# A block's scale product: from one four-pass product to two one-pass products on split numbers

## The diff under test

The scale is held as two numbers that the one-pass products take: its rounded value and the rounded rest. ScalarE makes four diagonals of each, eight in all, the second four in the buffer of the diagonals of the largest score; two waits guard that buffer. TensorE multiplies both sets by ones in one pass each and adds them up. VectorE rounds the scale and subtracts, two operations more per block. In step M the three products of 128, 128 and 256 columns, each waiting for its diagonals, become one of 512 that waits for all four.

```diff
--- before.py
+++ after.py
@@ -436,13 +436,16 @@
     probT = sb("probT", [P, RING, 2, COLS], F32R)
     x0T = sb("x0T", [P, B, KD], F32)
     running = [sb(f"running{n}", [P, COLS], F32) for n in range(2)]
-    diag = sb("diag", [P, 4, P], F32)
+
+    diag = sb("diag", [P, 4, P], F32R)
+    parts_of = sb("scale_parts", [P, 2, 4], F32R)
+    sums = sb("row_sums", [P, 2, 4], F32)
     top_eye = sb("top_eye", [P, 4, P], F32R)
     total = sb("total", [P, COLS], F32)
     scale = sb("scale", [P, COLS], F32)
 
     top, key_term = ([sb(f"{name}{n}", [P, 4], dt) for n in range(2)] for name, dt in (("row_top", F32R), ("centre_term", F32)))
-    rsum, rtotal = sb("row_sum", [P, 4], F32), sb("row_scale", [P, 4], F32)
+    rsum, rtotal = sums[:, 0, :], sums[:, 1, :]
 
     bank = W["bank"]
     sum_bank, stat_bank, qk_bank = bank[3], bank[4:6], bank[4:8]
@@ -455,6 +458,7 @@
     shifted, exp_done, term_done = sem("shifted"), sem("exp_done"), sem("term_done")
     high_done, low_done, summed = sem("high_done"), W["low_done"], W["summed"]
     total_full, total_read, total_inv, total_diag = sem("total_full"), sem("total_read"), sem("total_inv"), sem("total_diag")
+    inv_split = sem("inv_split")
     scale_full, scale_done, scaled = sem("scale_full"), W["scale_done"], sem("out_scaled")
     val_high, pv_done = sem("val_high"), sem("pv_done")
     out_done = W["out_done"]
@@ -637,14 +641,18 @@
                 q, = at
                 act.wait_ge(top_read, q + 1)
                 upto(act, shift_full, q)
+                upto(act, scale_full, q - 1)
                 for t in range(4):
                     act.activation(top_eye[:, t, :], ident[:, :], ACT.Copy, scale=top[q % 2][:, t:t + 1].bitcast(F32)).then_inc(top_diag, 1)
             if kind == "Y":
                 q, = at
-                act.wait_ge(total_inv, q + 1)
                 upto(act, scale_full, q)
-                for t in range(4):
-                    act.activation(diag[:, t, :], ident[:, :], ACT.Copy, scale=rtotal[:, t:t + 1]).then_inc(total_diag, 1)
+                for n, out in enumerate((diag, top_eye)):
+                    if n:
+                        act.wait_ge(shift_full, min(q + 2, BLOCKS))
+                    act.wait_ge(inv_split, 2 * q + n + 1)
+                    for t in range(4):
+                        act.activation(out[:, t, :], ident[:, :], ACT.Copy, scale=parts_of[:, n, t:t + 1].bitcast(F32)).then_inc(total_diag, 1)
             if kind == "M":
                 q, = at
 
@@ -781,11 +789,15 @@
                 q, = at
                 dve.wait_ge(total_full, q + 1)
                 dve.wait_ge(term_done, q + 1)
-                dve.tensor_tensor(rsum[:, :], stat_bank[q % 2][:, 0:4], key_term[q % 2][:, :], ALU.add).then_inc(total_read, 1)
+                dve.tensor_tensor(rsum, stat_bank[q % 2][:, 0:4], key_term[q % 2][:, :], ALU.add).then_inc(total_read, 1)
                 dve.wait_ge(total_read, q + 1)
 
-                upto(dve, total_diag, 4 * q)
-                dve.reciprocal(rtotal[:, :], rsum[:, :]).then_inc(total_inv, 1)
+                upto(dve, total_diag, 8 * q)
+                dve.reciprocal(rtotal, rsum).then_inc(total_inv, 1)
+                dve.wait_ge(total_inv, q + 1)
+                dve.tensor_copy(parts_of[:, 0, :], rtotal).then_inc(inv_split, 1)
+                dve.wait_ge(inv_split, 2 * q + 1)
+                dve.tensor_tensor(parts_of[:, 1, :], rtotal, parts_of[:, 0, :].bitcast(F32), ALU.subtract).then_inc(inv_split, 1)
             if kind == "O":
                 q, = at
                 b, h = divmod(q, 2)
@@ -866,11 +878,9 @@
                 mm.then_inc(top_full, 1)
             if kind == "M":
                 q, = at
-                for i, j in ((0, 1), (1, 2), (2, 4)):
-                    pe.wait_ge(top_diag, 4 * q + j)
-                    mm = pe.matmul(stat_bank[q % 2][:, i * P:j * P], W["ones_r"][:, :].to_broadcast([P, P]),
-                                   top_eye[:, i:j, :].rearrange("p t n -> p (t n)"), start=True, stop=True)
-                mm.then_inc(shift_full, 1)
+                pe.wait_ge(top_diag, 4 * (q + 1))
+                pe.matmul(stat_bank[q % 2][:, :], W["ones_r"][:, :].to_broadcast([P, P]), top_eye[:, :, :].rearrange("p t n -> p (t n)"), start=True, stop=True
+                          ).then_inc(shift_full, 1)
             if kind == "Y":
                 q, = at
                 pe.wait_ge(summed, CH * (q + 1))
@@ -880,9 +890,11 @@
                 mm.then_inc(total_full, 1)
             if kind == "R":
                 q, = at
-                pe.wait_ge(total_diag, 4 * (q + 1))
-                pe.matmul(stat_bank[q % 2][:, :], ones[:, :].to_broadcast([P, P]), diag[:, :, :].rearrange("p t n -> p (t n)"), start=True, stop=True
-                          ).then_inc(scale_full, 1)
+                for n, moving in enumerate((diag, top_eye)):
+                    pe.wait_ge(total_diag, 8 * q + 4 * n + 4)
+                    mm = pe.matmul(stat_bank[q % 2][:, :], W["ones_r"][:, :].to_broadcast([P, P]), moving[:, :, :].rearrange("p t n -> p (t n)"),
+                                   start=n == 0, stop=n == 1)
+                mm.then_inc(scale_full, 1)
             if kind == "V":
                 v, = at
                 q, c = divmod(v, CH)
```

## The program it belongs to

```python
weight = jnp.einsum('bhld,bhnd->bhln', q * scale, k * scale)
weight = jnp.where(full_mask[:, None, None, :], weight, neg)
weight = jax.nn.softmax(weight.astype(jnp.float32), axis=-1).astype(q.dtype)
out = jnp.einsum('bhln,bhnd->bhld', weight, v)
...
return out @ Wout
```

## Where the time went without the edit

| what | value |
|---|---|
| time, median of 3 runs | 255.69 us (255.06 to 256.16) |
| the profiled execution, time / span of its slowest core | 253.89 us / 252.1 us |
| TensorE busy | 242.6 us (96% of the span) |
| VectorE busy | 163.9 us (65%) |
| ScalarE busy | 157.3 us (62%) |
| GpSimd busy | 159.7 us (63%) |
| chain that ended last, share of TensorE / ScalarE / VectorE | 85% / 4% / 3% |
| scale product, line 884, its share of the chain | 2% |
| diagonals of the scale, line 647, their share of the chain | 1% |

### Profiler output for the unedited kernel

How to read it: one execution, slowest core, us unless ns; L and a number is a source line. 1 busy time by engine, 2 the same in 40 slices (tenths; PEclk the granted TensorE clock), 3 DMA queues, 4 the chain that set the end, 5 groups by cost and what they waited for, 6 DMA issues and landing times.

```text
span 252.1 us, 3971 instructions; the slowest of 8 cores (249.4 to 252.1 us)
## 1 busy us (share of the span) xinstructions
PE 242.6 (96%) x1349; PEld 198.7 (79%) x1349; DVE 163.9 (65%) x309; ACT 157.3 (62%) x298; POOL 159.7 (63%) x164
## 2 busy tenths in 40 slices
PE   7999799999999999999999999999999999899996
PEld 6987678688788886888888788777877776599995
DVE  1379848789978985868566895878902356454231
ACT  2566948699988849859638995889663013154330
POOL 2345987859997999799998799968950018200000
PEclk9999979999999999999999999999999999999999
DMA  5991420220001700000000000199955000000000
GB/s 97 258 322 46 168 83 4 85 83 13 0 0 48 289 0 1 0 0 3 0 0 0 5 0 0 34 367 296 303 210 193 1 0 3 1 1 3 0 0 23
DMA packets 5381, 18.53 MB, mean 74 GB/s; under 512 B 1128, under 2 KB 2158, under 8 KB 4080
## 3 DMA queue, kind: packets, MB, share of 16 engines
q1 hardware_dynamic: 4928, 18.25, 23.2%
q10 hardware_dynamic: 432, 0.02, 0.1%
HBM read 18.14 MB, written 0.13 MB: 72 GB/s over the span
## 4 chain that ended last, share of the span: by engine, by line
PE 85%; ACT 4%; DVE 3%; DMA 3%; issue 3%; POOL 1%; SPq 0%; DVEq 0%; ACTq 0%
PE bank L123 55%; PE late_bank L1258 4%; PE sbank L1275 3%; DMA stage<-in_ctx 3%; PE late_bank L1275 2%; PE late_bank L1134 2%; PE bank L821 2%; PE bank L884 2%; PE sbank L1258 2%; PE late_bank L1162 1%; PE bank L879 1%; PE bank L834 1%; ACT diag L647 1%; ACT sT_low L634 1%; PE bank L865 1%
## 5 line engine op out<-in xcount | busy, mean ns | idle before, releaser
L123 PE MATMUL bank<-qkT,keyT 128*128 128x512 f32 x312 | 79.1, 401 | 1.8 <-DVE keyT L722 1.1
L123 PE MATMUL bank<-probT,val 128*128 128x512 f32 x312 | 79.6, 402 | 0.0
L123 PEld LDWEIGHTS bank<-qkT,keyT 128*128 128x128 f32 x312 | 58.7, 192 | 15.7 <-DVE running L746 2.4
L123 PEld LDWEIGHTS bank<-probT,val 128*128 128x128 f32 x312 | 57.7, 188 | 14.8 <-issue 1.4
L746 DVE SCALAR_TENSOR_TENSOR running<-bank,bias,running 128x512 f32<-128x512 f32 x48 | 35.9, 747 | 17.6 <-ACT sT_low L634 9.5
L589 POOL TENSOR_TENSOR probT<-sT_high,probT 128x512 fp32r<-128x512 f32 x26 | 33.4, 1298 | 6.6 <-ACT probT L667 6.3
L589 POOL TENSOR_TENSOR probT<-sT_low,probT 128x512 fp32r<-128x512 f32 x26 | 33.3, 1296 | 3.6 <-ACT probT L667 3.5
L634 ACT ACTIVATE sT_low<-bank,bias 128x512 f32<-128x512 f32 x26 | 17.9, 687 | 16.1 <-PE bank L123 16.1
L667 ACT ACTIVATE probT<-sT_high 128x512 fp32r<-128x512 f32 x26 | 16.3, 629 | 7.1 <-PE bank L123 7.1
L667 ACT ACTIVATE probT<-sT_low 128x512 fp32r<-128x512 f32 x26 | 16.4, 629 | 4.8 <-PE bank L123 4.7
L634 ACT ACTIVATE sT_high<-bank,bias 128x512 f32<-128x512 f32 x26 | 17.4, 678 | 2.2 <-PE bank L123 2.2
(11 more groups left out here) (205 smaller groups left out, 376.3 us busy)
## 6 DMA issues: line engine op xcount, KB each, us to landing
w<-in_w SPq DMA_DIRECT2D x8, 1024.0 KB, 8.2
stage<-in_ctx SPq DMA_DIRECT2D x6, 512.0 KB, 6.1
wq<-in_wq SPq DMA_DIRECT2D x2, 512.0 KB, 10.0
wk<-in_wkT SPq DMA_DIRECT2D x2, 512.0 KB, 11.2
wv<-in_wv SPq DMA_DIRECT2D x1, 1024.0 KB, 7.7
wout<-in_wout SPq DMA_DIRECT2D x1, 1024.0 KB, 11.9
wqk<-in_wqk SPq DMA_DIRECT2D x1, 512.0 KB, 12.5
g1b<-in_g1b SPq DMA_DIRECT2D x1, 256.0 KB, 11.0
```

The lines of the kernel that those rows point to most:

```text
L123: mm = pe.matmul(out, weights(a), moving(b), start=first and n == 0, stop=last and n == 2)
```

## A guess before measuring

TensorE was taken to bound the kernel. The terms 0.4 - 0.39 + 0.9 + 0.1 - 0.4 gave about plus 0.6 us, of which 0.4 was kept: 256.1 us, range 254.5 to 257.4.

## Measured

The edit cost 1.8% of the run time.

| | before | after |
|---|---|---|
| time, median of 4 runs each | 255.59 us | 260.22 us (258.76 to 260.96) |
| ratio, 95% interval | | 1.018 [1.0143, 1.0217] |
| the profiled execution, time / span of its slowest core | 253.89 / 252.1 us | 259.70 / 257.8 us |
| TensorE busy on that core | 242.6 us | 241.7 us |

The kernel became slower by 4.6 us (260.22 - 255.59), although TensorE has less to do. The first rows are from the page of the kernel after: its head, and the busy time of each engine (PE is TensorE, PEld its weight loads, DVE VectorE, ACT ScalarE, POOL GpSimd).

What follows compares the result with a forecast made beforehand.

Steps and rivals of the forecast that it cites:

- a saving on TensorE against a wait for ScalarE: Whole change: the product's saving and the longer wait for the added diagonals nearly cancel, leaving plus 0.4 us.
- Added work: Per block: four more diagonals on ScalarE, 1.28 us a set, and two small VectorE operations, the first about 0.2 us.
- The saving: On TensorE: minus 0.39 us at the second block's scale product, minus 0.4 us in all for the top products.
- TensorE bounds the kernel, and a product of four passes at 0.86 us becomes two of one pass at 0.47 us: Each block's scale product: minus 0.39 us when nothing holds it, at about 0.235 us per one-pass product.
- The rounding on VectorE costs about 0.2 us, like the reciprocal: Ahead of the first diagonal: the first added VectorE operation delays it about 0.2 us, by the reciprocal's 0.18 us.
- The third block loses 0.9 us: TensorE already waits 0.28 us for ScalarE: plus 0.6 us, and another 0.3 us for roundings queued behind the diagonals.
- roundings queued behind the added diagonals: Third block, on ScalarE: roundings behind the diagonals should cost another 0.3 us, an estimate.
- The first block loses 0.4 us: Scale product already waits on the diagonals, ending 1.12 us later; now 1.28 + 0.24 us, plus 0.4 us.
- The fourth block loses 0.1 us, its slack covers most: Slack of about a third of a microsecond is eaten by the added diagonals: plus 0.1 us.
- The second block gains the full 0.39 us, and the top products 0.4 us in all: Second block's scale product comes long after its diagonals, saving 0.39 us; one top product replaces three, minus 0.1 us a block.
- The strongest way to the other side: TensorE catches up out of its buffers: After the first and third blocks buffered value work absorbs the wait: 253.9 us; faster was given 0.15.

## Afterwards

### Why the prediction was wrong

Forecast was no change, 256.1 us; measured were 260.2 us, 4.6 us more than before. The main cause is that the split makes ScalarE build twice as many diagonals in a step for which TensorE waits: with the low part alone left out (four diagonals, one product) the kernel took 256.5 us, 3.7 us less. The second cause is the cast that rounds the scale, which waits for GpSimd: with a second reciprocal in its place, all else kept, the kernel took 258.8 us; and where the low part is left out, the second reciprocal took the time from 256.5 to 254.5 us. So the shorter products, with a single pass for the scale, save only 1.1 us.

The mechanism was in the forecast (a saving on TensorE against a wait for ScalarE). The step that failed is its sum, the price of the added work and what is left of the saving, and both missed on the same side. Added work was to cost 0.4, 0.9 and 0.1 us in the first, third and fourth block, 1.4 us in all; by the trace it cost 0.95, 1.75 and 0.65 us, 3.35 us, with the clock up. The saving was to be 0.79 us and came to 0.22 us. The tail added 0.32 us, and the fall of the clock, which had no term, came on top.

- *TensorE bounds the kernel, and a product of four passes at 0.86 us becomes two of one pass at 0.47 us.* Right for the products themselves: 0.47 us in the second block's chain, and 0.23 us for the single top product, forecast 0.24 us. That TensorE bounds the stretches around them did not hold in the changed kernel, as the points below show.
- *The rounding on VectorE costs about 0.2 us, like the reciprocal.* This step failed. The cast took 0.79 us in the third and 0.89 us in the fourth block and ended 0.02 to 0.03 us after the GpSimd operation that was running. Size and shape of an operation did not price it; what ran beside it did.
- *The third block loses 0.9 us.* Its direction was right, its size half: 0.87 us to the first product, 0.55 us through the products and 0.33 us behind them make 1.75 us. The 0.33 us met the 0.3 us that the forecast gave to roundings queued behind the added diagonals, but by luck: with four diagonals instead of eight that stretch stayed as long. In five cores a further 1.2 us came (the stretch up to the fourth block's sums took 15.37 us, in the other three cores 14.18 us), because TensorE's pauses of 1.15 and 0.68 us were followed by a granted clock of 0.50. With TensorE kept at work in those pauses the clock held and that stretch was 14.18 us in all eight cores. The forecast had no term for the clock.
- *The first block loses 0.4 us.* It lost 0.95 us. The wait for the second set came about as forecast: from begin to end the scale product went from 1.12 to 1.67 us. Not seen was that ScalarE's rounding of keys queues behind it and holds VectorE and through it TensorE's transposes. Queueing on ScalarE had been counted for the third block only. Leaving out the second set gave back 1.17 us of the stretch up to the third block's top product.
- *The fourth block loses 0.1 us, its slack covers most.* It lost 0.65 us (its scale product went from 1.02 to 1.67 us); with a second reciprocal instead of the cast 0.30 us. The slack was spent by the cast before the second set began.
- *The second block gains the full 0.39 us, and the top products 0.4 us in all.* The stretch with the second block's scale product and the third block's top product gained 0.22 us, not 0.49 us: 0.13 us by the top product, and behind the start of the scale product 0.08 us (14.72 to 14.64 us). With the low part left out, so with one product less, it gained no more: TensorE reached VectorE's read-out of the value sums sooner and waited for it. The stretches that hold the other three top products gained nothing: from the first block's maximum to the second's 31.48 and 31.47 us, from there to the first block's sums 7.03 and 7.12 us, from the fourth's maximum to the third's sums 10.72 us both times.
- *The strongest way to the other side: TensorE catches up out of its buffers.* It did not. Behind the third block the value products wait for GpSimd's subtraction, and the stretch became longer, by 0.33 us. The time given for this way was also added up wrongly: 255.69 less about 2 us is 253.7 us, not 253.9 us.
- Not forecast: the tail, which the change does not touch, is 0.32 us longer in all three measured kernels that hold the cast, and not in the two that round by a second reciprocal. Why is open.

### What to carry to other kernels

A shorter operation on the busy engine is worth its time only where that engine is the last to arrive; here the price was paid in a chain of VectorE, ScalarE and TensorE, for which TensorE waited in three of four blocks. Count the operations between a result and its use, engine by engine, and look at what queues behind each before adding up savings. For tiny VectorE operations on such a chain, look at what GpSimd does at that moment, and choose a form that takes one input and is no copy: here a reciprocal that rounds as it writes cost 0.18 us where the cast cost up to 0.9 us.

### What the runs showed of the hardware

- A cast of 128x4 numbers on VectorE lasted 0.50 to 0.90 us beside GpSimd's operations, and a subtraction of two such tiles, begun while a GpSimd operation ran, 0.43 to 0.84 us (0.16 us where the cast had waited before it), while a reciprocal beside the same operations took 0.18 us.
- The granted clock of TensorE fell to half (1.2 GHz) after TensorE had been busy 0.63 of 2 us, in five of eight cores running the same instructions, and in none of the eight when transposes filled TensorE's pauses around the third block's scale product. The three cores whose clock held are those whose clock had already fallen once between 28 and 37 us (0.81 granted in that stretch, 1.00 in the other five); with the transposes, and with the second reciprocal, five cores had not fallen then either, and none of them fell in the third block.
- In the tail a copy of VectorE out of a PSUM bank starts 0.35 us later in the kernels with the cast. First the kernel after, then the one with a second reciprocal, timeline of core 4:

```profile
216.43 0.72 POOL L419 TENSOR_TENSOR cpart<-cpart 128x256 f32<-128x256 f32 x1
...
217.32 0.69 DVE L1081 COPY pt<-late_bank 128x512 f32<-128x512 f32 x1 [0.82 <-PE late_bank L1228]
```

```profile
216.64 0.73 POOL L419 TENSOR_TENSOR cpart<-cpart 128x256 f32<-128x256 f32 x1
...
217.16 0.69 DVE L1082 COPY pt<-late_bank 128x512 f32<-128x512 f32 x1 [0.47 <-PE late_bank L1229]
```

In all eight cores, with the cast in the program the copy starts after GpSimd's operation has ended (217.15 us); without it, it starts while that operation runs (until 217.37 us). Why a cast some 25 us earlier should matter there was not tried and stays open.
